# A decoder layer in one pipeline: another first batch, and another order of the steps in each slot

## The chip, the cores and the metric

One Trainium2 chip, one core of it. The metric is the device time of one execution in microseconds (us), the median of the runs shown; lower is better. Five engines of the core work side by side, each through its own list of instructions in order: PE (TensorE, matmuls), ACT (ScalarE), DVE (VectorE), POOL (GpSimd) and SP (SyncE, which here only issues DMA transfers). They wait for each other on semaphores.

## The reference

A decoder layer over x (16 batches of 256 tokens, 128 features) in three parts, each followed by a layer norm of x plus the part's result. All is float32.

1. A selective state space block: a projection to 256 channels and a gate of 256; a convolution over 4 taps, silu (u); a projection of u to dt (64), B (16) and C (16), each RMS-normalised; dt = softplus of a second projection. For each of 16 states n the recurrence h = exp(dt·A) h + dt·u·B runs over the tokens; y = sum over n of h·C, plus u·D, times silu(gate); an out projection.
2. Cross attention with 8 heads of 128 to 1024 keys (16 x 64 context tokens of 96 features), softmax over scores that are scaled by 1.5 about their mean.
3. A mixture of 8 experts (relu, squared), of which the two with the highest sigmoid weights count, their weights normalised to sum 1.

## The kernel before

Everything of one batch fits on the chip; the batches flow through one software pipeline. `run_pipeline` (line 86) calls each engine's `iteration(i)` for i = -3 to 17, the middle ones as a loop on the chip. In iteration i the attention of batch i is computed, and beside it the front (projections, convolution, dt) of batch i+2, the scans of batch i+1, the experts of batch i-1 and the last norm of batch i-2. An iteration has 8 slots h, one for each head (the head of slot h is h - 2). The pieces of all these batches are written out by hand in the order in which each engine is to do them; nothing else sets the order. So a piece waits for all that stand ahead of it in its engine's slot.

In a slot PE makes four `scores` (three one-pass matmuls into the banks `st[0]`, `st[1]` in turn), four `weigh` (exponentials times values into `gb`), and for the head three slots ahead `queries`, two `row_gaps` and two `row_sums`, from which ACT (`half_gap`) and DVE (`row_max`) find each row's largest score; `rows` (PE) and a copy by ACT (line 760) put it into the queries as one more row, so that ACT's `exp_scores` needs no shift. ACT's copies q_hi and q_all (lines 763, 766) free the bank `gaps`, which `queries` and `row_gaps` share. Slots 4 to 7 have a pair of experts each.

A state of the scan: ACT makes da (`decay`, two exponentials), POOL makes db (`drive`), both into rings of four; DVE scans them into the bank `state` (`scan`, line 974), multiplies by C there (`read_out`, line 982) and adds to `ysum` (`add_state`, line 988). The tables SCANS and DECAYS say which n stand in which slot. `ysum` begins as u·D (`start_sum`, POOL). After state 15 DVE multiplies by the gate (y, line 1056), PE projects (line 579), DVE normalises, PE transposes; then `queries` of the batch's first head can start in slot 7.

Iterations -2 and -1 have no attention. In them the layer of batch 0 runs up to its x1, and the weights are prepared once (`prepare`, ahead of iteration -1): PE multiplies query by key weights and value by out weights (`fold`), ACT and DVE split the results and the keys in a high and a low part (key_hi, key_lo, wqk_lo, w1_hi, w1_lo), and `first_values` (PE, line 422) with `keep_values` (ACT) make the 16 blocks of the projected values in slots 0 to 5 of iteration -1.

## Time and profile before

| what | value |
|---|---|
| median of 3 runs | 1405.41 us (1403.82 to 1406.41) |
| profiled execution | 1403.55 us, of which the span from first to last instruction is 1401.8 us |
| busy: PE, DVE, ACT, POOL | 1302.3, 1213.2, 1017.9, 626.2 us (93, 87, 73, 45% of the span) |
| mean granted clock of TensorE | 0.962 of full speed |
| HBM | 56 GB/s over the span |

Busy time counts the bars of an engine, and bars of PE overlap, as a matmul starts before the one ahead has ended. The granted clock is 1.00 at 2.4 GHz and 0.50 at 1.2 GHz. Line numbers (L974) are those of the kernel.

### The profile page before, as it was taken

To read this page: it belongs to the slowest core of one execution; us is meant where nothing else is said; L and a number is where in the kernel's file an instruction comes from. 1 tells how busy PE (TensorE), PEld (TensorE's weight loads), DVE (VectorE), ACT (ScalarE), POOL (GpSimd) and SP (SyncE) were. 2 spreads that over 40 slices of the span, in tenths; PEclk is the share of its full clock that TensorE was granted. 3 is DMA by queue.
4 is the path that set the end of the run, shared out by engine and by line. 5 is a ranking of instruction groups with operands and counts; after the bars stand their busy time and mean duration, and the time that the engine had idled before them with its cause. 6 is when DMAs were issued, how large, how long until landed. Compare 5 with 4: busy or idle time off the path is not lost.

```text
span 1401.8 us, 28031 instructions
## 1 busy us (share of the span) xinstructions
PE 1302.3 (93%) x8288; PEld 1116.3 (80%) x8288; DVE 1213.2 (87%) x2925; ACT 1017.9 (73%) x2282; POOL 626.2 (45%) x517
## 2 busy tenths in 40 slices
PE   4455999999999999999999999999999999999996
PEld 2223888889898888889898888989888888888885
DVE  3989799999999999999999999999999999895333
ACT  4455778788778788787878788787877887775542
POOL 2454544544454544554555535444545534540100
PEclk9665999999999999999999999999999999999997
DMA  5122111220212111211212111221112111110000
GB/s 187 38 91 67 55 45 62 69 66 31 73 61 71 61 37 65 67 65 38 64 60 71 61 41 61 67 65 50 62 50 71 61 39 61 65 35 1 5 1 8
DMA packets 32843, 78.83 MB, mean 56 GB/s; under 512 B 3824, under 2 KB 15408, under 8 KB 32784
## 3 DMA queue, kind: packets, MB, share of 16 engines
q1 hardware_dynamic: 32336, 77.90, 16.8%
q8 instruction: 30, 0.49, 0.1%
q10 hardware_dynamic: 448, 0.20, 0.1%
q14 instruction: 29, 0.24, 0.1%
HBM read 75.46 MB, written 2.62 MB: 56 GB/s over the span
## 4 chain that ended last, share of the span: by engine, by line
PE 74%; DVE 16%; issue 6%; ACT 2%; DMA 1%; DVEq 0%; POOL 0%; SPq 0%; ACTq 0%; POOLq 0%
PE gb L452 27%; PE st L437 7%; PE st L438 7%; PE st L439 7%; DVE state L974 5%; PE gaps L466 5%; PE fb L507 4%; PE sums L476 4%; DVE state L982 3%; DVE ysum L988 2%; DVE vz L1025 2%; PE mb L636 1%; PE fb L492 1%; PE gaps L518 1%; PE sums L526 1%
## 5 line engine op out<-in xcount | busy, mean ns | idle before, releaser
L452 PE MATMUL gb<-vals,p_t 128*128 128x128 f32 x4096 | 525.3, 276 | 2.8 <-DVE acc L1086 2.4
L452 PEld LDWEIGHTS gb<-vals,p_t 128*128 128x128 f32 x4096 | 503.0, 192 | 28.6 <-issue 12.3
L863 POOL TENSOR_TENSOR db<-dtu,b_all 128x512 f32<-128x512 f32 x256 | 357.9, 1411 | 74.0 <-DVE state L974 63.5
L974 DVE TENSOR_TENSOR_SCAN state<-da,db 128x512 f32<-128x512 f32 x256 | 335.1, 1309 | 13.0 <-POOL db L863 4.1
L679 ACT ACTIVATE p_t<-st 128x512 f32<-128x512 f32 x512 | 301.9, 591 | 35.0 <-PE st L439 34.2
L888 POOL TENSOR_TENSOR q_lo<-q_all,q_hi 96x256 fp32r<-96x256 f32 x128 | 109.0, 852 | 360.6 <-ACT q_all L766 360.6
L437 PE MATMUL st<-q_hi,key_hi 97*128 97x512 f32 x512 | 230.8, 451 | 9.3 <-ACT p_t L679 9.3
L688 ACT ACTIVATE da<-dt,a_neg 128x256 f32<-128x256 f32 (+1 forms) x512 | 229.5, 500 | 1.4 <-POOL dt L901 1.2
L718 ACT ACTIVATE w<-gaps 128x512 f32<-128x512 f32 x256 | 152.8, 597 | 78.4 <-PE gaps L466 78.4
L438 PE MATMUL st<-q_lo,key_hi 97*128 97x512 f32 x512 | 203.3, 397 | 0.0
L439 PE MATMUL st<-q_hi,key_lo 97*128 97x512 f32 x512 | 202.3, 395 | 0.0
L996 DVE CUSTOM_DVE_ANT_0 larger<-sums,w 128x512 f32<-128x512 f32 x256 | 175.4, 685 | 19.5 <-PE sums L476 19.5
L982 DVE TENSOR_TENSOR state<-state,c_all 128x512 f32<-128x512 f32 x256 | 177.3, 692 | 8.4
L988 DVE TENSOR_TENSOR ysum<-ysum,state 128x512 f32<-128x512 f32 x256 | 175.4, 685 | 7.6
L760 ACT ACTIVATE q_hi<-sums 1x256 fp32r<-1x256 f32 x128 | 48.3, 377 | 136.7 <-PE sums L526 135.8
L466 PE MATMUL gaps<-key_gap,q_hi 96*128 96x512 f32 x256 | 119.2, 466 | 4.9 <-ACT q_all L766 3.9
L439 PEld LDWEIGHTS st<-q_hi,key_lo 97*128 97x128 f32 x512 | 96.6, 189 | 23.0
L437 PEld LDWEIGHTS st<-q_hi,key_hi 97*128 97x128 f32 x512 | 97.8, 191 | 19.6 <-ACT p_t L679 11.7
L438 PEld LDWEIGHTS st<-q_lo,key_hi 97*128 97x128 f32 x512 | 97.9, 191 | 9.2
L476 PE MATMUL sums<-key_sum,q_hi 96*128 96x512 f32 x256 | 104.3, 407 | 0.5 <-DVE mx L996 0.5
L466 PEld LDWEIGHTS gaps<-key_gap,q_hi 96*128 96x128 f32 x256 | 48.5, 190 | 50.9 <-ACT w L718 16.1
L878 POOL TENSOR_TENSOR step_w<-step_e,step_w 128x512 f32<-128x512 f32 x16 | 25.8, 1615 | 124.0 <-DVE step_w L1063 124.0
(147 smaller groups left out, 1897.4 us busy)
## 6 DMA issues: line engine op xcount, KB each, us to landing
b_all<-bc_rows SPq DMA_DIRECT2D x64, 512.0 KB, 3.6
c_all<-bc_rows SPq DMA_DIRECT2D x64, 512.0 KB, 4.9
x_t<-in_x_t SPq DMA_DIRECT2D x16, 128.0 KB, 2.0
x_tok<-in_x SPq DMA_DIRECT2D x16, 128.0 KB, 4.6
out<-out_tok SPq DMA_DIRECT2D x16, 128.0 KB, 1.8
w<-in_w SPq DMA_DIRECT2D x2, 512.0 KB, 9.4
p_t<-in_wq_t SPq DMA_DIRECT2D x1, 512.0 KB, 6.1
p_t<-in_wo SPq DMA_DIRECT2D x1, 512.0 KB, 7.5
```

Source lines behind the costliest of these rows:

```text
L437: mm(st[c % 2][:, :], key_hi[:, ks], hi, start=True, stop=False)
L438: mm(st[c % 2][:, :], key_hi[:, ks], lo, start=False, stop=False)
L439: mm(st[c % 2][:, :], key_lo[:, ks], hi, start=False, stop=True).then_inc(st_full, 1)
L452: m = mm(gb[:, k:k + H], p_t[:, kt, a, 128 * qt:128 * qt + 128], vals[:, kt, 2 * (h // 2) + a, :], start=kt == 0 and k == 0, stop=kt == KT ...
L466: mm(gaps[:, :], q_hi[0:CD, h, 128 * qt:128 * qt + 128], key_gap[:, :], start=True, stop=True).then_inc(gaps_full, 1)
L679: fn(p_t[:, CH * (h % 2) + c, :, :], st[c % 2][:, :].rearrange("p (a q) -> p a q", a=2), ACT.Exp).then_inc(p_ready, 1)
L688: m = fn(da[:, n % RING, ct, t], dt[:, ct, t], ACT.Exp, scale=a_neg[:, ct, n:n + 1])
L863: tt(db[:, n % RING], dtu[:, :, :], b_all[:, n % HALF:n % HALF + 1, :].to_broadcast([128, CT, L]), ALU.mult).then_inc(db_ready, 1)
L974: v.tensor_tensor_scan(state[:, :], da[:, n % RING].rearrange("p c t -> p (c t)"), db[:, n % RING].rearrange("p c t -> p (c t)"), 0.0, ALU ...
L982: v.tensor_tensor(states, states, c_all[:, n % HALF:n % HALF + 1, :].to_broadcast([128, CT, L]), ALU.mult).then_inc(hc_ready, 1)
L988: v.tensor_tensor(ysum[:, :, :], ysum[:, :, :], state[:, :].rearrange("p (c t) -> p c t", c=CT), ALU.add).then_inc(ysum_done, 1)
L996: v.tensor_tensor_reduce(larger[:, KEYS // 2 * qt:KEYS // 2 * (qt + 1)], sums[:, :], spread[:, qt, :], 0.5, LOWEST, ALU.add, ALU.max, mx[: ...
```

## The change

For batch 0 alone: DVE doesn't add the states to `ysum`. It reads state n-1 after scan n, into one of eight pieces of p_t (still unused), the scans use the banks `state` and `fb` in turn, and PE sums the 16 pieces and the skip into `gb` by multiplying with the identity (`first_sum`, `first_skip`). DVE makes dt and dtu itself (`first_steps`), which POOL does for the other batches. The preparation of the weights is split: what needs only the keys and w1 (loaded first, `key_loads`) runs in slots 2 to 4 of iteration -2, PE's `fold` in slot 4 of iteration -2, `low_queries` after y. For batch 1 the scans stand in other slots (`SECOND_SCANS`): 4 to 7 move out of iteration -1 and slots 0, 1 of iteration 0, and slots 2 to 5 have three each.

In all iterations the pieces inside a slot stand in another order. On PE `queries` moves to the head of the slot (slot 7 excepted), the two `weigh` of the head before come together behind `rows`. On ACT the second decay moves to the head, the first exponential ahead of q_hi, the third decay ahead of the experts' square. On DVE the routing's second half, the normalisations and the convolution's halves move; on POOL u moves ahead of q_lo.

```diff
+SECOND_SCANS = {(-1, 6): (None, None, 0), (-1, 7): (1, None, None), (0, 0): (2, None, None), (0, 1): (3, None, None), (0, 2): (4, 5, 6), (0, 3): (7, 8, 9), (0, 4): (10, 11, 12), (0, 5): (13, 14, 15)}
+SECOND_DECAYS = {(-1, 6): (None, 0, 1), (-1, 7): (2, None, None), (0, 0): (3, None, None), (0, 1): (4, None, None), (0, 2): (5, 6, 7), (0, 3): (8, 9, 10), (0, 4): (11, 12, 13), (0, 5): (14, 15, None)}
...
+def first_added(h):
+    return [n - 1 for n in SCANS[(h - 1) % HEADS] if n] + [N - 1] * (h == FIRST)
...
+        key_loads = [(ident[:, :], d["ident"]), (ctx_t[:, :], d["ctx_t"]), (w1[:, :], d["w1"])]
...
@@ PE @@
+            def first_sum(n):
+                pe.wait_ge(hc_ready, n + 1)
+                mm(gb[:, :], ident[:, :], hc_first(n).rearrange("p c t -> p (c t)"), start=n == 0, stop=False).then_inc(ysum_done, 1)
+            def first_skip():
+                pe.wait_ge(skip_ready, 1)
+                mm(gb[:, :], ident[:, :], ysum[:, :, :].rearrange("p c t -> p (c t)"), start=False, stop=True).then_inc(first_summed, 1)
...
+                    if at(i, -2) and h == 4:
+                        fold()
+                    if valid_head(g + LEAD) and h < HEADS - 1:
+                        queries(i, g, h, nh)
+                    if at(i, -1) and h < FIRST:
+                        for k in value_parts(h):
+                            first_values(k)
+                    if valid(jf) and h == 3:
...
...
                     if valid_head(g):
                         scores(g, hd, 0)
                     if valid_head(g + 2):
                         rows(g + 2)
+                    if at(i, -2) and h == 7 or at(i, -1) and h <= FIRST:
+                        for n in first_added(h):
+                            first_sum(n)
+                        if h == FIRST:
+                            first_skip()
+                    if valid_head(g - 1):
+                        weigh(g - 1, (hd - 1) % HEADS, 2, pairs)
                     if valid_head(g + LEAD) and h == HEADS - 1:
                         queries(i, g, h, nh)
                     if valid_head(g - 1):
                         weigh(g - 1, (hd - 1) % HEADS, 3, pairs)
+                    if valid(jf) and h == 0:
+                        pe.wait_ge(mb_drained, front_base(jf) + 1)
+                        for ct in range(CT):
+                            m = mm(mb[:, L * ct:L * ct + L], in_w[:, I + 128 * ct:I + 128 * ct + 128], x_t[:, :], start=True, stop=True)
+                        m.then_inc(mb_full, 1)
                     if valid_head(g + LEAD) and h < HEADS - 1:
                         row_gaps(g + LEAD, nh, 0)
...
                     if valid_head(g + LEAD) and h < HEADS - 1:
                         row_sums(g + LEAD, nh, 0)
...
                     if valid(jf) and h == 2:
                         pe.wait_ge(u_ready, jf + 1)
...
+                    if valid_head(g):
+                        scores(g, hd, 1)
...
-            run_pipeline(pe, iteration, fold)
+            run_pipeline(pe, iteration)
...
@@ ACT @@
+                    decay_part(0)
+                    if valid(jf) and h == 2:
+                        act.wait_ge(sg_log_ready, jf + 1)
+                        fn(sg[:, :, :], sg[:, :, :], ACT.Exp).then_inc(sg_ready, 1)
+                    decay_part(1)
...
+                    if valid_head(g):
+                        exp_scores(g, hd, 0)
                     if valid_head(g + LEAD):
                         act.wait_ge(q_full, g + LEAD + 1)
                         fn(q_hi[0:CD, nh, :], gaps[0:CD, 0:L], ACT.Copy).then_inc(q_hi_ready, 1)
...
                     if valid_head(g):
                         exp_scores(g, hd, 1)
-                    decay_part(1)
+                    if experts:
+                        hidden_relu(je, p)
+                    decay_part(2)
                     if valid(jf) and h == 0:
...
                         fn(vz[:, CT:2 * CT, :], mb[:, :].rearrange("p (c t) -> p c t", c=CT), ACT.Copy).then_inc(mb_drained, 1)
                     if experts:
                         square(je, p)
...
                     if valid_head(g):
                         exp_scores(g, hd, 3)
...
+                    if valid(jf) and h == 2:
+                        act.wait_ge(mb_full, front_base(jf) + 3)
+                        fn(xd_sq[:, :], mb[0:G3, 0:L], ACT.Square).then_inc(xd_sq_ready, 1)
+                        fn(xd[:, :], mb[0:G3, 0:L], ACT.Copy).then_inc(mb_drained, 1)
...
@@ POOL @@
                     drive_part(1)
+                    if valid(jf) and h == 2:
+                        channels(jf)
                     drive_part(2)
+                    if valid(jf) and h == 5 and not at(jf, 0):
+                        pool.wait_ge(step_w_ready, jf + 1)
...
@@ DVE @@
+            def low_queries():
                 dve.wait_ge(wqk_hi_set, 1)
                 v.tensor_tensor(wqk_lo[:, :, :], wqk[:, :, :], wqk_hi[:, :, :].bitcast(F32), ALU.subtract).then_inc(wqk_lo_set, 1)
...
+            def first_steps():
+                dve.wait_ge(step_w_ready, 1)
+                v.tensor_tensor(step_w[:, :, :], step_e[:, :, :], step_w[:, :, :], ALU.subtract).then_inc(step_r_ready, 1)
+                dve.wait_ge(step_r_ready, 1)
+                v.tensor_tensor(dt[:, :, :], step_s[:, :, :], step_w[:, :, :], ALU.add).then_inc(dt_ready, 1)
+                dve.wait_ge(dt_ready, 1)
+                dve.wait_ge(u_ready, 1)
+                v.tensor_tensor(dtu[:, :, :], dt[:, :, :], u[:, :, :], ALU.mult).then_inc(dtu_ready, 1)
...
+                if at(js, 0):
+                    if n >= 2:
+                        dve.wait_ge(hc_ready, n - 1)
+                elif due(past := N * js + n):
...
+                    if n >= KT:
+                        dve.wait_ge(ysum_done, n - KT + 1)
...
                     def read_part(k):
-                        if valid(jd) and SCANS[h][k] is not None:
-                            read_out(jd, SCANS[h][k])
+                        if at(jd, 0) and ns[k] is not None:
+                            if ns[k]:
+                                read_out(0, ns[k] - 1)
+                            if ns[k] == N - 1:
+                                read_out(0, N - 1)
+                        elif valid(jd) and ns[k] is not None:
+                            read_out(jd, ns[k])
                     def add_part(k):
-                        if valid(jd) and SCANS[h][k] is not None:
-                            add_state(jd, SCANS[h][k])
+                        if valid(jd) and ns[k] is not None and not at(jd, 0):
+                            add_state(jd, ns[k])
...
+                    if at(i, -2) and h == 2:
+                        key_pairs()
                     scan_part(0)
...
+                    if at(i, -2) and h == 4:
+                        low_keys()
+                        shifted_weights()
                     if valid(js) and h == 6:
...
+                        if at(js, 0):
+                            dve.wait_ge(first_summed, 1)
+                            v.tensor_tensor(y[:, :, :], gb[:, :].rearrange("p (c t) -> p c t", c=CT), gate[:, :, :], ALU.mult).then_inc(y_ready, 1)
+                            low_queries()
...
                     add_part(2)
+                    if valid(jo) and h == 1:
+                        if due(past := 16 * jo):
+                            dve.wait_ge(out_stored, past)
+                        normalise(2, jo, out_tok, acc2)
+                    if valid(jf) and h == 0:
+                        convolve(jf, (2, 3))
```

## Rows read from the trace of the kernel before

**Rows 1.** Timeline: y, first queries, first weights (start us, duration us, engine, line, instruction).

```profile
98.66 1.27 DVE L1056 TENSOR_TENSOR y<-ysum,gate 128x512 f32<-128x512 f32 x1
...
107.56 0.53 PE L518 MATMUL gaps<-x_hi,wqk_hi 128*96 128x256 f32 x1 [2.38 <-DVE x_lo L1052]
...
141.19 1.91 PE L452 MATMUL gb<-vals,p_t 128*128 128x128 f32 x8
```

**Rows 2.** Windows, prologue: stretch, length, busy of PE, PEld, DVE, ACT, POOL, clock, DMA.

```profile
105.00:140.00 35.00, 20.23 (x49) 12.26 (x49) 32.98 (x60) 19.04 (x43) 16.61 (x14) 0.50 0.20 67
```

**Rows 3.** Windows of single periods: one in the middle, one as the scans end.

```profile
674.81:753.38 78.57, 77.69 (x517) 68.04 (x515) 74.02 (x184) 62.43 (x142) 38.82 (x32) 1.00 0.18 59
...
1224.70:1303.30 78.60, 77.61 (x517) 66.92 (x515) 55.18 (x155) 49.94 (x113) 19.98 (x18) 1.00 0.05 16
```

**Rows 4.** Timeline of PE and ACT in slot 1 of a steady iteration.

```profile
674.75 0.38 ACT L760 ACTIVATE q_hi<-sums 1x256 fp32r<-1x256 f32 x1 [1.48 <-PE sums L526]
...
674.93 1.05 PE L452 MATMUL gb<-vals,p_t 128*128 128x128 f32 x8
...
675.43 0.37 ACT L766 ACTIVATE q_all<-gaps 96x256 f32<-96x256 f32 x1
...
675.95 0.47 PE L466 MATMUL gaps<-key_gap,q_hi 96*128 96x512 f32 x1
...
676.50 0.40 PE L437 MATMUL st<-q_hi,key_hi 97*128 97x512 f32 x1
...
676.73 0.40 PE L438 MATMUL st<-q_lo,key_hi 97*128 97x512 f32 x1
...
678.15 1.05 PE L452 MATMUL gb<-vals,p_t 128*128 128x128 f32 x8
...
679.93 0.49 PE L437 MATMUL st<-q_hi,key_hi 97*128 97x512 f32 x1 [0.73 <-ACT p_t L679]
...
681.04 0.90 ACT L688 ACTIVATE da<-dt,a_neg 128x256 f32<-128x256 f32 x2
...
681.84 0.60 ACT L679 ACTIVATE p_t<-st 128x512 f32<-128x512 f32 x1
```

**Rows 5.** Chain of waits in a steady period (start us, us, what); first and last DVE piece.

```profile
750.70 0.22 DVE vz L1025
...
765.69 0.35 DVE acc L1086
```

**Rows 6.** Timeline of DVE in the first batch.

```profile
45.40 1.21 DVE L965 TENSOR_TENSOR vals<-p_t 128x1016 f32<-128x1016 f32 x1
...
50.77 1.22 DVE L974 TENSOR_TENSOR_SCAN state<-da,db 128x512 f32<-128x512 f32 x1
...
83.09 1.23 DVE L974 TENSOR_TENSOR_SCAN state<-da,db 128x512 f32<-128x512 f32 x1
...
85.16 0.69 DVE L988 TENSOR_TENSOR ysum<-ysum,state 128x512 f32<-128x512 f32 x1
...
85.98 1.23 DVE L974 TENSOR_TENSOR_SCAN state<-da,db 128x512 f32<-128x512 f32 x1
```

**Rows 7.** Timeline of POOL in the first batch.

```profile
29.25 1.27 POOL L904 TENSOR_TENSOR dtu<-dt,u 128x512 f32<-128x512 f32 x1
```

**Rows 8.** Timeline of PE: first_values, four half products in each row.

```profile
51.08 3.78 PE L422 MATMUL st<-late,larger 96*128 96x512 f32 x4 [0.69 <-ACT late L666]
...
57.31 1.98 PE L422 MATMUL st<-late,larger 96*128 96x512 f32 x4 [1.23 <-ACT vals L674]
```

**Rows 9.** Windows around these two (columns as in rows 2).

```profile
51.00:54.00 3.00, 2.92 (x4) 1.37 (x5) 2.86 (x4) 1.76 (x4) 1.89 (x1) 0.50 0.00 0
...
57.00:60.00 3.00, 1.98 (x4) 0.68 (x4) 3.00 (x3) 1.53 (x4) 2.83 (x3) 1.00 0.20 46
```

**Rows 10.** One line of the kernel, all its instructions (shortest, median, longest ns).

```profile
L1025 DVE SCALAR_TENSOR_TENSOR vz<-hs,chan,vz x96: 468/474/1483, 8.4 to 1145.7; 128x256 f32<-128x256 f32 x96
```

**Rows 11.** Window of slot 4 of iteration 0 (columns as in rows 2).

```profile
155.06:163.41 8.35, 8.35 (x54) 7.12 (x54) 7.56 (x17) 6.22 (x15) 2.37 (x2) 1.00 0.37 126
```

More of the change, by code:

```diff
@@ L293, in decoder @@
         ysum_done = sem("ysum_done")
+        first_summed = sem("first_summed")
         y_ready = sem("y_ready")
@@ L351, in other_weights @@
             def other_weights():
+                for dst, src in key_loads:
+                    sp.dma_start(dst, src).then_inc(keys_loaded, 16)
                 for dst, src in other_loads:
@@ L536, in iteration @@
                     experts = valid(je) and h in EXPERT_SLOTS
+                    if at(i, -2) and h == 4:
[5 more added lines that the diff above has]
+                            first_values(k)
+                    if at(i, 0) and h == 0:
+                        folded()
+                    if valid(jf) and h == 3:
+                        pe.wait_ge(xd_sq_ready, jf + 1)
+                        pe.wait_ge(mb_drained, front_base(jf) + 3)
+                        mm(mb[0:G3, 0:L], group_mean[:, :], xd_sq[:, :], start=True, stop=True).then_inc(mb_full, 1)
                     if valid(js) and h == 7:
@@ L581, in iteration @@
                         m.then_inc(mb_full, 1)
-                    if valid(jf) and h == 0:
-                        pe.wait_ge(mb_drained, front_base(jf) + 1)
-                        for ct in range(CT):
-                            m = mm(mb[:, L * ct:L * ct + L], in_w[:, I + 128 * ct:I + 128 * ct + 128], x_t[:, :], start=True, stop=True)
-                        m.then_inc(mb_full, 1)
-                    if valid_head(g + LEAD) and h == HEADS - 1:
-                        row_gaps(g + LEAD, nh, 1)
-                    if experts and (p == 0 or not last(je)):
-                        expert_hidden(je, p)
-                    if valid_head(g):
-                        scores(g, hd, 2)
-                    if valid_head(g):
-                        weigh(g, hd, 0, pairs)
+                    if valid_head(g + LEAD) and h == HEADS - 1:
+                        row_gaps(g + LEAD, nh, 0)
                     if valid(jf) and h == 2:
@@ L627, in iteration @@
                         m.then_inc(fb_full, 1)
-                    if experts:
-                        if last(je) and p < PAIRS - 1:
-                            expert_hidden(je, p + 1)
-                        expert_outs(je, p)
                     if valid(jf) and h == 3:
```

274 lines of the change are left out of this document (136 added, 138 removed).

## The prediction, made before the change was run

> **What bounds the kernel now.** I read the busy shares by stage first, then one repeat of the steady period, then the timeline inside it, and last the chain of waits. The run has three parts. Before the first weighted sum of values (L452) at 141.19 us [rows 1] DVE is the busy engine: in the 35 us from 105 on it works 32.98 us, PE 20.23 at a granted clock of 0.50 [rows 2]. The prologue is DVE's. From then on the program repeats every 78.57 us with PE busy 77.69 and DVE 74.02 [rows 3]. The end, after the last head, is a chain of small steps, whose order hardly changes.
>
> PE's 99% hides something. A score matmul (L437) takes 0.40 us by its bar, but the next starts 0.23 us after it [rows 4]. By such start-to-start steps (0.234 for 512 columns of one pass, 0.112 for the 128-column halves of L452, 0.118 and 0.216 for 256 columns) the matmuls of one period come to 74.7 us, so 3.7 us of each period are stalls. The Trainium skill (Perfetto Trace Analysis, opening note) calls matmul busy time a bad measure of closeness to the limit, because matmuls are pipelined; the trace agrees, 0.40 against 0.23. By the busy share only 0.9 us a period could be won, by the steps 3.7.
>
> Where they lie, in the slot at 674 us: L452 begins at 674.93, its eight steps need 0.9, yet row_gaps starts 1.02 later, waiting for ACT's copy q_all (0.37 from 675.43) [rows 4]. This 0.13 to 0.2 us comes in each of the eight slots: 1.6 us. In the same slot L437 starts 1.78 us after the L452 group at 678.15 that needs 0.9, because ACT's exponential (p_t) is late [rows 4]: 0.9 us. Weights that wait for DVE's acc cost 0.3; the other 0.9 is small. The chain of waits runs through DVE without a break from the convolution at 750.70 to the acc at 765.69 [rows 5]: DVE is the second bound. It spends some 3 us of a period waiting, so it could do the period in about 75.5. In the period in which the scans run out, DVE is busy 55.18 us and the period is still 78.60 [rows 3]: mainly the order on PE and ACT sets it.
>
> **First batch.** One state of batch 0 now takes 2.89 us on DVE (scan at 83.09, next at 85.98), of which the add into ysum, from 85.16, is 0.82 [rows 6]. Sixteen adds removed: 13.1 us. The read moves behind the next scan, into another bank, at the same cost. The weight preparation between 45.40 and 50.77 [rows 6], 5.4 us, goes into waits of the first 30 us, where DVE, ACT and POOL stand for a round trip each; only low_queries (about 1.0) comes back, beside the out projection. Of the three POOL steps that make dt and dtu (dtu 1.27 [rows 7], the other two alike) DVE does three at 0.69, the length of an add [rows 6]: 0.58 each, 1.7 less a wait, 1.4. That takes 18.9 us off DVE.
>
> It doesn't all come through. PE must now do 16 state sums and the skip beside 16 value products, all of one shape, and in one order. Four half products took 3.78 us at clock 0.50 and 1.98 at 1.00 [rows 8, 9], so one product costs 1.9 or 1.0, 33 of them 62 or 33 us, against some 44 us between the folded weights (about 39 us, as I walk it) and y. I take the fast level: PE had it from 57 us with 1.98 of 3 us busy [rows 9], and here it has more to do. By the Trainium skill (TensorE: Matmul & The Clock Gate, What's actually happening) the slow clock is the default and activity lifts it; the rows at both levels agree, and by it this stretch would be paid at 1.0. Walking the order at that level, two waits appear: z-gate's input stands behind sums 0 to 2, which holds ACT and so decay 6, about 3 us; and x_proj stands behind value 7 and sums 4 to 6, ACT waits for it with xd_sq, and decay 11 is late, about 6 us. Against these 9 us, batch 1's convolution meets less of POOL's backlog: one step of it takes 0.47 us in the median and 1.48 at worst [rows 10], so its eight steps are 3.5 us or twice that, and I credit 4.5; with old idles of 1.5 that is 6. So 18.9 - 9 + 6: y moves from 98.66 to about 83, and the first queries from 107.56 [rows 1] to 90.5. **-17 us.** Bounds: -19 - 6 = -25 if neither wait appears, -2 if PE stays at the slow level and the 29 us of it show by half.
>
> **The second batch's scans.** From the first queries to the first weights are 33.6 us [rows 1], with 9 scans. Four (n = 4 to 7) move behind it: 11.6 us of DVE at 2.89 each. But each of these slots has a round trip queries, copies, gaps, sums, two row maxima, of about 5.6 us when DVE is free, and slot 0 has the convolution: I take **-7.5**. Then slots 2 to 5 of iteration 0 get three scans each instead of two on average. They have no experts yet; one is 8.35 us long with DVE busy 7.56 [rows 11]. Four such slots have some 6.5 us of DVE to spare, the scans bring 11.6: **+5**, as the row maxima at the end of each slot are now late for PE. POOL shares these slots, so +9 at worst, +2 at best.
>
> **The order in a slot, every period.** What PE does is the same, and a switch between one-pass and two-pass matmuls costs nothing by the starts, so splitting or joining the groups is free. I walk one slot from PE's first instruction. Queries now come first (0.35), then scores 0 (0.70), rows (0.17), then both halves of the old head's weights, 1.79: row_gaps wants q_all at 3.01. ACT gets the rows at 1.43, copies 0.28, does the first exponential 0.48, then q_hi and q_all 0.65, and PE sees it 0.14 later: 2.98. The 0.2 us stall goes, if ACT is free at 1.43. Before, ACT had 1.48 us idle there [rows 4]; now the second decay (a pair takes 0.80 until the next starts, 681.04 to 681.84 [rows 4]) fills it. By the walk the stalls are then 1.0 in slot 1 (sigma's chain still sits before the exponential), 0.4 to 0.6 in slot 2 (decays 9, 10 and the sg exponential ahead of the row: q_all 0.4 late; u on POOL just in time because it moved ahead of q_lo), 0.25 in slot 3, 0.45 in slot 6 (decay between relu and square), 0.1 in slot 7, none in 0, 4 and 5: 2.4 instead of 3.7. DVE must follow: the rows are wanted 0.5 us earlier in the slot, and the final normalisation (0.5) moved behind the row maximum that gates them in slot 1. SP issues the same loads, w1 third instead of twelfth (the fold waits for all of them and found them landed at 25.7 us before); its waits on hc_ready are met earlier. DVE gives perhaps the greater part of the 1.3: I take **-1.1 us a period**, times 15 periods' worth of slots from 172 to 1366 us: **-17**. Bounds: -2.5 a period (-37) if the remaining stalls overlap with DVE's waits; +2 (+30) if the bars' full lengths count on ACT (0.90 for a pair, 0.59 for an exponential), since then it reaches the row late in slots 1, 2, 3 and 6.
>
> **Sum.** The profiled execution took 1403.55 us (span 1401.8). 1403.55 - 17 - 7.5 + 5 - 17 = 1367; the median of the runs is 1.9 above it, so 1369.
>
> **Rivals.**
> *DVE holds the period.* For it: its unbroken 15 us in the chain [rows 5] and 74 of 78.6 busy [rows 3]; against it: the equal period with DVE at 55. Only the prologue's 19.5 remain: 1386.
> *The fuller head of the slot makes ACT late (the slower side).* Place: the row copy in slots 1, 2, 3 and 6, where two decays, or decays and sigma's exponential, now stand ahead of it, and a decay there waits for a scan that DVE ends about when the slot begins (scan 7 for decay 10). Behind it wait exponential 0, q_all and so row_gaps. It decides from +1.3 us a period, which eats the 19.5; at +2, 1405.4 - 19.5 + 30 = 1416. Against it: ACT's idle of 1.48 at this place.
> *PE becomes the bound of the first batch* at the slow clock, because its gaps keep the clock low as between 105 and 140 us (20.23 of 35 us busy at 0.50 [rows 2]): the gain of 17 shrinks to 2: 1384.
> *The change doesn't do what it says*: DVE waits for the sums, and the order nets nothing; 1402 to 1408.
>
> **How the numbers follow.** Forecast 0.56 (own range 1355 to 1382), DVE's period 0.16, PE's first batch 0.10, no change 0.05, slower 0.13. The range leaves out the slower case, no change, and about 0.02 below: 1348 to 1392. Faster 0.82, same 0.05, slower 0.13; 0.2%, 2.8 us, is about what a measurement can tell here.
>
> **What the profile after would show.** Right: the first L452 near 117 us (141.19 before); y of batch 0 near 83; no DVE adds before it; DVE waiting for decays 6 and 11; periods near 77.5; L452 to row_gaps about 0.9. Slots 2 to 5 of iteration 0 about 1 us longer each. Wrong: a period at or above 78.5, PE waiting for q_all by 0.4 us in most slots (ACT late), PE at 0.50 through 40 to 80 us with DVE waiting for ysum_done. It would be wrong by most if ACT's head of the slot is worth more than the stalls it removes, as that counts fifteen times.

## The result and the profile after

1456.18 us median (1455.82 to 1457.46, 4 runs) against 1404.91 before (4 runs): ratio 1.0368, 95% interval 1.0354 to 1.0382. The change makes the kernel 51 us slower, where 36 faster was forecast. The profiled execution has a span of 1454.7 us.

The first batch did what it was to do. From the timeline of after, PE, DVE (the lines that answer to [rows 1]):

```profile
84.23 0.69 DVE L1154 TENSOR_TENSOR y<-gb,gate 128x512 f32<-128x512 f32 x1 [2.41 <-PE gb L455]
91.64 0.53 PE L560 MATMUL gaps<-x_hi,wqk_hi 128*96 128x256 f32 x1 [2.38 <-DVE x_lo L1140]
119.53 1.05 PE L494 MATMUL gb<-vals,p_t 128*128 128x128 f32 x8
```

y stands 14.4 us earlier, the first queries 15.9, the first weights 21.7. The out projections of batches 0 and 1 begin at 84.97 and 159.82 (99.98 and 177.14 before), so 17.3 us are won when the steady periods begin. All the loss is in those. From one out projection to the next, the periods on the way into and inside the loop on the chip take 81.68, 86.68, 85.83, 86.70 and so on to 85.39; before, each took 78.5 to 78.6. The periods just outside the loop differ from before by half a microsecond (79.41 where before had 78.90, 79.31 where it had 79.80).

The page of after names the place. Line, engine, operation, count, then busy and mean ns, then idle time in front and what ended it; and the queue on which code arrives (packets, MB, share):

```profile
q14 instruction: 74, 0.61, 0.1%
...
L494 PE MATMUL gb<-vals,p_t 128*128 128x128 f32 x4096 | 543.8, 282 | 42.9 <-DVE acc L1186 42.9
...
L1050 DVE TENSOR_TENSOR_SCAN state<-da,db 128x512 f32<-128x512 f32 x248 | 337.7, 1362 | 70.4 <-issue 59.9
```

DVE stands 59.9 us, in 9 gaps of about 6.65, in front of a scan, "issue": it waits for nothing that the profile shows. The loop runs ten times, so it has 9 back-edges. The timelines of DVE and PE at one of them:

```profile
847.94 0.68 DVE L1069 TENSOR_TENSOR ysum<-ysum,state 128x512 f32<-128x512 f32 x1
854.91 1.23 DVE L1050 TENSOR_TENSOR_SCAN state<-da,db 128x512 f32<-128x512 f32 x1 [6.30 <-issue]
...
857.65 2.08 PE L494 MATMUL gb<-vals,p_t 128*128 128x128 f32 x8 [4.37 <-DVE acc L1186]
...
859.95 0.63 PE L480 MATMUL st<-q_lo,key_hi 97*128 97x512 f32 x1
```

The stretch behind it in the view by windows (columns as in [rows 2]), and the queue of code in the gap itself, from 848.6 to 854.9:

```profile
857.60:861.60 4.00, 3.95 (x14) 3.57 (x15) 3.90 (x16) 0.56 (x2) 0.00 (x0) 0.50 0.00 0
...
q14 instruction: 2, 0.02, 1.2%
```

The last addition of one pass through the loop ends at 848.6, the first scan of the next starts 6.3 later. PE, whose weights wait for DVE's acc, stands 4.37, and then has 4 us at the granted clock of 0.50, with bars of 0.63 where the same matmul otherwise has 0.40. The queue of code has 74 packets of 8.2 KB where before had 29: 45 more, 5 for each of the 9 back-edges, of which two fall into the gap. Asked for the stretch from 441 to 1110 us, the DMA view of before shows no packet of code at all; the one of after, from 490 to 1170, shows 39.

### The profile page after: what moved, and what is told of

Same layout as the page of the kernel before. It is cut to its first block and busy times, and to the rows that moved or that the text cites. A ratio compares the mean times of both kernels' runs of the same rounds, so it can differ in the third digit from the quotient of the medians.

```text
span 1454.7 us, 28081 instructions
## 1 busy us (share of the span) xinstructions
PE 1333.0 (92%) x8322; PEld 1143.5 (79%) x8322; DVE 1225.7 (84%) x2912; ACT 1009.8 (69%) x2282; POOL 607.8 (42%) x514
## 5 line engine op out<-in xcount | busy, mean ns | idle before, releaser
L494 PE MATMUL gb<-vals,p_t 128*128 128x128 f32 x4096 | 543.8, 282 | 42.9 <-DVE acc L1186 42.9
L494 PEld LDWEIGHTS gb<-vals,p_t 128*128 128x128 f32 x4096 | 517.3, 197 | 63.6 <-DVE acc L1186 46.5
L922 POOL TENSOR_TENSOR db<-dtu,b_all 128x512 f32<-128x512 f32 x256 | 342.8, 1351 | 149.7 <-DVE state L1050 76.8
L1050 DVE TENSOR_TENSOR_SCAN state<-da,db 128x512 f32<-128x512 f32 x248 | 337.7, 1362 | 70.4 <-issue 59.9
L734 ACT ACTIVATE p_t<-st 128x512 f32<-128x512 f32 x512 | 294.5, 596 | 93.9 <-PE st L481 90.6
L951 POOL TENSOR_TENSOR q_lo<-q_all,q_hi 96x256 fp32r<-96x256 f32 x128 | 103.7, 810 | 321.5 <-ACT q_all L826 320.3
L479 PE MATMUL st<-q_hi,key_hi 97*128 97x512 f32 x512 | 226.0, 441 | 9.5 <-ACT p_t L734 9.5
L1063 DVE TENSOR_TENSOR state<-state,c_all 128x512 f32<-128x512 f32 x240 | 166.1, 692 | 6.9
L1069 DVE TENSOR_TENSOR ysum<-ysum,state 128x512 f32<-128x512 f32 x240 | 164.2, 684 | 6.9 <-DVE state L1063 0.5
L518 PE MATMUL sums<-key_sum,q_hi 96*128 96x512 f32 x256 | 109.8, 429 | 0.9 <-DVE mx L1077 0.7
L1269 DVE SCALAR_TENSOR_TENSOR acc<-fb,top_w,acc 128x128 f32<-128x128 f32 x210 | 63.7, 345 | 9.1 <-PE fb L549 6.7
```

Source lines behind the costliest of these rows:

```text
L479: mm(st[c % 2][:, :], key_hi[:, ks], hi, start=True, stop=False)
L494: m = mm(gb[:, k:k + H], p_t[:, kt, a, 128 * qt:128 * qt + 128], vals[:, kt, 2 * (h // 2) + a, :], start=kt == 0 and k == 0, stop=kt == KT ...
L734: fn(p_t[:, CH * (h % 2) + c, :, :], st[c % 2][:, :].rearrange("p (a q) -> p a q", a=2), ACT.Exp).then_inc(p_ready, 1)
L922: tt(db[:, n % RING], dtu[:, :, :], b_all[:, n % HALF:n % HALF + 1, :].to_broadcast([128, CT, L]), ALU.mult).then_inc(db_ready, 1)
L1050: v.tensor_tensor_scan((fb if at(js, 0) and n % 2 else state)[:, :], da[:, n % RING].rearrange("p c t -> p (c t)"), db[:, n % RING].rearra ...
L1063: v.tensor_tensor(hc_first(n) if at(js, 0) else states, states, c_all[:, n % HALF:n % HALF + 1, :].to_broadcast([128, CT, L]), ALU.mult).t ...
```

## Experiments: where the loop of DVE lies

Theory: the new order doesn't stall DVE; its code has to be fetched again at each back-edge, because the loop begins at another place of DVE's program than before. Counted in the built programs, DVE has 828 instructions ahead of its loop (842 before), 328 in it (328 before). Rival: the first scan of an iteration waits for something late under the new order.

**pad14**: 14 instructions that do nothing useful, ahead of DVE's first wait.

```diff
+            for k in range(14):
+                ms(spare[:, k:k + 1], 0.0)
             dve.wait_ge(chan_loaded, 16)
```

> The changed kernel with 14 one-element writes (to a spare tile) added to DVE before its first wait; nothing else. The changed kernel's DVE program has 14 instructions fewer ahead of its loop than the one before (828 against 842), while the loop has 328 in both; the writes bring the loop back to the place it had. Placement theory: the 9 gaps of DVE of about 6.6 us at the loop's back-edge come from code that has to be fetched again because of where the loop lies; here they go, the instruction queue q14 falls from 74 packets to about 29, and the time falls by 9 periods x 7 us = 63 to about 1390. Order theory: the gaps come from what the first scan of an iteration waits for under the new order; they stay, q14 stays near 74, time 1456 to 1458.

Measured 1397.7 us (1396.27 to 1398.79), ratio to before 0.9947 (0.9929 to 0.9965): 58.5 us below the changed kernel. The page, and DVE at the same step of the loop:

```profile
q14 instruction: 29, 0.24, 0.1%
```

```profile
813.78 0.68 DVE L1072 TENSOR_TENSOR ysum<-ysum,state 128x512 f32<-128x512 f32 x1
814.49 1.48 DVE L1053 TENSOR_TENSOR_SCAN state<-da,db 128x512 f32<-128x512 f32 x1
```

The scan starts 0.03 us after the addition ends, the 45 packets are gone. The order of the work is the changed kernel's to the last step, so the rival falls. 58.5 us over 9 back-edges is 6.5 each, about the length of a gap. That is not because nothing hid it: PE stood for 4.37 us of the 6.3, and the 4 us at half clock behind it cost some 2 (an estimate from the two clocks).

**unrolled**: the same loop written out on DVE alone.

```diff
-            run_pipeline(dve, iteration)
+            for i in range(-3, B + 2):
+                iteration(i)
```

> The changed kernel with DVE's loop written out (no branch on DVE; the same order of work). Placement theory: no back-edge, so no gap of 6 us ahead of a first scan; q14 has more packets, spread over the run and fetched ahead; about 1390, a little less or more as register work goes and code streams. Order theory: the gaps stay, 1450 to 1458.

1397.86 us (1393.0 to 1399.55). 46 packets of code, spread over the run; the idle time in front of the scans is 11.9 us in all instead of 70.4. The written-out code arrived in time where the jump back waited.

**before_pad64**: the kernel before, with 64 such writes.

```diff
+            for k in range(64):
+                ms(spare[:, k:k + 1], 0.0)
             dve.wait_ge(chan_loaded, 16)
```

> The kernel before with 64 one-element writes added to DVE before its first wait; nothing else. Placement theory: the loop of DVE moves by half of one 8 KB packet of code, to a place where it no longer stays loaded; gaps of about 6 us at each back-edge appear in the old order too, q14 rises from 29 to about 74 packets, and the time goes to about 1405 + 63, and some 4 us for the writes themselves: 1468 to 1473. If it falls on a place that is good as well, 1405 to 1410. Order theory: 1405 to 1410 and no new packets.

1452.27 us, ratio 1.0340 (1.0317 to 1.0363): 48 us lost with not one step of the work changed. Its page, and the scan in the view by lines:

```profile
q14 instruction: 75, 0.61, 0.1%
```

```profile
L977 DVE TENSOR_TENSOR_SCAN state<-da,db 128x512 f32<-128x512 f32 x256 | 337.6, 1319 | 53.1 <-issue 30.6 <-POOL db L864 13.3 <-DVE ysum L991 1.0
```

The queue has 46 packets more than before. The loss is less than the 63 us forecast because the gaps are shorter: nine of 4.3 to 4.6 us, each ahead of the first scan of a pass (the view puts two of them down to POOL). In the one from 850.2 to 854.7 one packet arrives, where the changed kernel's gap had two:

```profile
q14 instruction: 1, 0.01, 1.2%
```

**pad142**: pad14 with 128 writes more.

> pad14 with 128 writes more ahead of DVE's loop. If packets of 128 instructions are what counts, the loop has the same place within a packet as in pad14: about 30 packets on q14, no gap of 6 us, and 1398 plus at most 9 for the writes themselves, 1398 to 1407. If it is the length of the program ahead of the loop (the further, the worse), or any other step: q14 near 75 packets and 1455 or more.

1398.36 us, 30 packets, no gaps. So 842 and 970 instructions ahead of the loop are good places, 828 and 906 bad ones, as they would be if 128 instructions brought the same place back.

The Trainium skill (Runtime: NRT & Kernel Launch, Instruction fetch mechanics) says that code streams in sequence through a small buffer, and that a jump to code outside it waits for a fetch. The gaps and the packets in them agree. By that section's 256 instructions in a block of 16 KiB, a packet of this queue, measured at half that, holds an estimated 128. A loop of 328 would then lie on three or four packets, depending on where it begins. That this one packet decides is an argument from these numbers; the exact border, and why a back-edge brings five packets and not one, is not shown. What is shown: the place alone costs 48 to 58 us.

**pad14_norm** tests a smaller suspect: SP stores a batch and only then loads the rows b, c of states 12 to 15, and the changed order makes the store later.

```diff
+                    if valid(jo) and h == 1: ... normalise(2, jo, out_tok, acc2)
                     if valid(js) and h == 6:
                         normalise(0, js, x1, res1)
...
-                    if valid(jo) and h == 1: ... normalise(2, jo, out_tok, acc2)
```

> pad14 with the final normalisation (normalise(2), which lets SP store the batch and then load the b and c rows of states 12 to 15) put back ahead of the last scan of slot 1 on DVE. Late-rows theory: SP's store, and behind it the rows, come some microseconds later in the new order and POOL's db waits 64 us for them in all; here that wait falls to under 10 us and the time is 5 to 15 us below pad14. Rival: the wait lies beside other work, as the states 12 to 15 are scanned three slots later; no difference above 0.2 percent.

1398.54 us against 1397.7: no difference. POOL's wait for the rows fell from 64.1 to 35.4 us and nobody needed it.

## Experiments: the first batch and the order apart

**first_alone** has the reworked first batch and second scans, and from iteration 1 on the old order on all four engines; **order_alone** is the kernel before with the new order from iteration 1 on. Both have 842 instructions ahead of DVE's loop.

```diff
+            def either(i):
+                (iteration if isinstance(i, int) and i < 1 else iteration_other)(i)
-            run_pipeline(pe, iteration)
+            run_pipeline(pe, either)
```

> The changed kernel with the 14 writes of pad14, and from iteration 1 on the old order of the steps on all four engines: the reworked first batch and the second batch's scans alone. If, as the traces of pad14 and of before say (out projection of batch 1 at 160.8 against 177.1, steady periods 79.06 against 78.55), the first batch is worth 16 to 17 and the new order costs 0.5 a period and now and then 1.3 more: 1387 to 1389, faster than every kernel so far. If the prologue's gain is given back at the end: 1397 to 1404.

1388.79 us, ratio 0.9894 (0.9881 to 0.9907): the first batch is worth 15 us, and this is the fastest of the kernels here that do the whole work.

> The kernel before with the new order on all four engines from iteration 1 on; DVE's program as long ahead of its loop as before (842), so no code is fetched again. Order costs: 1404 + 15 periods x 0.5 + some single periods 1.3 longer: 1410 to 1416. By the prediction's own term for the order: 1404 - 17 = 1387.

1413.59 us, ratio 1.0073 (1.0061 to 1.0085): the order costs 9.8 us. The three parts, -15.0, +9.8 and +58.5, come to +53.3, against +51.3 measured.

One steady period of order_alone and of first_alone in the view by windows (us, then busy and count of PE, PEld, DVE, ACT, POOL, granted clock, DMA):

```profile
806.70:885.85 79.15, 77.81 (x515) 68.34 (x514) 75.90 (x183) 61.79 (x141) 37.48 (x33) 1.00 0.18 58
```

```profile
786.30:864.82 78.52, 77.67 (x516) 67.93 (x515) 74.03 (x184) 62.38 (x141) 38.84 (x33) 1.00 0.18 59
```

0.63 us a period. Now what PE itself waited for in these periods, from the view of waits (who waits, for whom, us in total, times, longest). First first_alone, whose order is the old one; the same view of a period of before has the same sums, line for line:

```profile
PEld gaps L509 <- ACT w L889: 1.6, 8, 0.3
...
PEld st L480 <- ACT p_t L850: 0.9, 1, 0.9
PE st L480 <- ACT p_t L850: 0.7, 1, 0.7
...
PEld sums L569 <- DVE mx L1376: 0.5, 2, 0.3
PEld fb L790 <- ACT x_t L1110: 0.2, 1, 0.2
PEld fb L550 <- ACT late L880: 0.2, 1, 0.2
PE gb L495 <- DVE acc L1637: 0.2, 1, 0.2
```

No wait for q_all is in the list, but the list can't show one this short: it holds the idle time between bars, and the bars of PE overlap. The starts show it. In [rows 4] row_gaps starts at 675.95, 0.15 behind the end of ACT's copy q_all (675.43 and 0.37); in all eight slots of that period, and of first_alone's, it starts 0.14 to 0.15 behind that copy, whatever else the slot holds. From the last step of the weights to row_gaps pass some 0.24 us where weights follow each other at 0.112, which makes 1.00 us a period. Then order_alone:

```profile
PEld sums L526 <- DVE mx L1307: 1.3, 2, 0.8
PEld gaps L466 <- ACT w L842: 1.0, 5, 0.3
PEld st L437 <- ACT p_t L803: 0.9, 1, 0.9
PE st L437 <- ACT p_t L803: 0.7, 1, 0.7
PEld fb L507 <- ACT late L833: 0.5, 1, 0.5
...
PE sums L526 <- DVE mx L1307: 0.3, 1, 0.3
PEld sums L476 <- DVE mx L1307: 0.3, 1, 0.3
```

One slot of order_alone, slot 5:

```profile
872.54 0.36 PE L518 MATMUL gaps<-x_hi,wqk_hi 128*96 128x256 f32 x1
...
873.83 2.00 PE L452 MATMUL gb<-vals,p_t 128*128 128x128 f32 x16
874.03 0.38 ACT L1017 ACTIVATE q_hi<-sums 1x256 fp32r<-1x256 f32 x1 [0.48 <-PE sums L526]
874.43 0.60 ACT L803 ACTIVATE p_t<-st 128x512 f32<-128x512 f32 x1
...
875.18 0.38 ACT L1025 ACTIVATE q_all<-gaps 96x256 f32<-96x256 f32 x1
875.71 0.47 PE L466 MATMUL gaps<-key_gap,q_hi 96*128 96x512 f32 x1
```

Here too row_gaps starts 0.15 behind the end of q_all, and so it does in seven of the eight slots: the wait is 0.82 us a period by the same measure, where it was 1.00. The wait for the exponential of slot 1 (p_t) is untouched, the waits for DVE's row maxima (mx) have grown from 0.5 to 1.3 and have reached the matmuls, and the experts' wait for ACT (late) has grown. Gone is the wait for DVE's acc, 0.32 by the starts. DVE and PE of order_alone in slots 2 and 3:

```profile
851.90 0.67 DVE L1293 TENSOR_TENSOR state<-state,c_all 128x512 f32<-128x512 f32 x1
852.61 0.69 DVE L1299 TENSOR_TENSOR ysum<-ysum,state 128x512 f32<-128x512 f32 x1
853.22 0.69 DVE L1307 CUSTOM_DVE_ANT_0 larger<-sums,w 128x512 f32<-128x512 f32 x1
...
853.83 2.05 DVE L1285 TENSOR_TENSOR_SCAN state<-da,db 128x512 f32<-128x512 f32 x1
...
853.97 0.39 PE L526 MATMUL sums<-ident_r,mx 128*97 128x128 f32 x2 [0.33 <-DVE mx L1307]
```

DVE works without a break from 838 on; the row maximum at 853.22 is only its turn then, and the rows on PE wait for it. By the starts the waits for mx are 0.25 and 0.48 us (0.03 in all before) and those for late 0.3 (none before). So the order took away 0.5 us a period at acc and q_all and brought 1.0 at mx and late: a net 0.5 of its 0.63.

## Experiments: why the order costs

Theories: rows (the new order asks for the row maxima before DVE has them); port (POOL's products beside DVE's scans lengthen them: in pad14 what goes beyond the scans' and normalisations' short form is 3.3 us a period, 1.3 before); ACT's fuller head of the slot, a rival of the prediction.

**One engine undone.** pad14, with one engine's old order from iteration 1 on (`either` on that engine alone).

> pad14 with POOL's order alone as before from iteration 1 on. Port theory: DVE's scans and normalisations of pad14 are lengthened where they lie beside POOL's products (3.29 us of a period above their short form, 1.31 before); it is POOL's new order that brings them together, and here the excess falls to about 1.3 and the period to 78 or less, 1380 to 1388. Rows theory: it is PE's asking for the row maxima earlier (waits of 0.24, 0.46 and at times 1.0 ahead of rows); nothing changes here, 1396 to 1400, or it gets worse.

> pad14 with PE's order alone as before from iteration 1 on. Rows theory: the waits ahead of rows go (rows stand behind the weights' third group again), the wait of row_gaps for q_all comes back at 0.1 to 0.2 a slot; a period of about 78.5, 1388 to 1391. Port theory: DVE's excess stays at 3.3 us, the period stays at 79 or above: 1396 or more.

> pad14 (1397.7) with DVE's order alone as before from iteration 1 on. If DVE's own new order makes its row maxima late: 1388 to 1395. If the four orders belong together, as old_pool and old_pe say: well above pad14, 1410 to 1460.

1430.25, 1450.78 and 1396.88 us. The first two tell no theory apart: they make new waits. In old_pool PE waits 2.1 us in each period for u, which POOL now makes too late for the new place of the x projection; in old_pe the queries come late for ACT's new order, and PE waits for q_hi and q_all in all eight slots (4.9 and 3.6 us). The orders of PE, ACT and POOL belong together. DVE's own order makes no difference to be measured (1396.88 against 1397.7).

**rows_later**: in order_alone, the rows behind the third group of weights.

```diff
-                    if valid_head(g + 2):
-                        rows(g + 2)
                     if valid_head(g - 1):
                         weigh(g - 1, (hd - 1) % HEADS, 2, pairs)
+                    if valid_head(g + 2):
+                        rows(g + 2)
```

> order_alone with one step of PE's order undone: the rows (ident_r times mx) of each slot stand behind the third group of weights again, 0.9 us later. Rows theory: the waits of PE for DVE's mx in slots 2 and 3 of order_alone (0.25 and 0.48 us) go, and the period falls from 79.16 to 78.4 or 78.5: 1402 to 1405. Port theory: what is late on DVE is late for the next consumer too; less than half of it comes back, 1409 to 1414. A third way: ACT copies the row first, so a later row holds the exponential and q_all, and the time rises above 1414.

1480.65 us: the third way, and far beyond it. The waits for mx go, but ACT copies the row first in its slot, so everything behind that copy comes later: in a period PE waits 6.3 us for q_hi and 5.1 for q_all (7 times each). A step of PE can't be moved alone past a step that ACT has in a fixed place.

**light_old, light_new**: two products of POOL cut to 8 of 256 columns, in before and in order_alone. These two kernels, and the light ones below, leave out the rest of that work.

```diff
-                tt(db[:, n % RING], dtu[:, :, :], b_all[:, n % HALF:n % HALF + 1, :].to_broadcast([128, CT, L]), ALU.mult).then_inc(db_ready, 1)
+                tt(db[:, n % RING, :, 0:8], dtu[:, :, 0:8], b_all[:, n % HALF:n % HALF + 1, 0:8].to_broadcast([128, CT, 8]), ALU.mult).then_inc(db_ready, 1)
...
-                        tt(q_lo[0:CD, nh, :], q_all[:, nh % 2, :], q_hi[0:CD, nh, :].bitcast(F32), ALU.subtract).then_inc(q_lo_ready, 1)
+                        tt(q_lo[0:CD, nh, 0:8], q_all[:, nh % 2, 0:8], q_hi[0:CD, nh, 0:8].bitcast(F32), ALU.subtract).then_inc(q_lo_ready, 1)
```

> The kernel before with POOL's two commonest products, db and q_lo, computed on 8 of 256 columns alone (the rest of db and q_lo stays at the zero of a first fill), in the old order. POOL then holds the memory beside DVE's scans less. Both theories: DVE's excess falls from 1.31 by a little, as it comes from dt and dtu there; the period stays at 78.3 to 78.6, as PE and ACT set it: 1398 to 1404, the first batch perhaps 3 less.

> The same two products cut to 8 columns in order_alone (old first batch, new order). Port theory: the excess of DVE falls from 2.94 us a period to about 1.1, the row maxima come in time, and the new order is at least as fast as the old one in the same cut: period 78.3 or less, 1385 to 1402. Rows theory: the order itself asks too early, so the waits for mx stay and the period is still about 0.5 above light_old's: 1407 to 1413.

1391.6 and 1398.21 us; periods 78.35 and 79.06. DVE's excess is 0.67 us a period in both, and the new order is still 0.7 a period slower. The lengthening is real: a scan takes 1.23 us alone and 2.05 in the fence above, where POOL makes db until 854.78. The Trainium skill (SBUF — State Buffer, SBUF: two separate sides) has DVE and GpSimd share one pair of ports, and the trace agrees. But it isn't what the order costs, so the port theory falls for this order. The times themselves missed what was written: both first batches became 7 to 8 us faster.

**dve_light_old, dve_light_new**: DVE's multiplication by c and its addition cut to 8 columns.

```diff
-                v.tensor_tensor(states, states, c_all[:, n % HALF:n % HALF + 1, :].to_broadcast([128, CT, L]), ALU.mult).then_inc(hc_ready, 1)
+                v.tensor_tensor(states[:, :, 0:8], states[:, :, 0:8], c_all[:, n % HALF:n % HALF + 1, 0:8].to_broadcast([128, CT, 8]), ALU.mult).then_inc(hc_ready, 1)
...
-                v.tensor_tensor(ysum[:, :, :], ysum[:, :, :], state[:, :].rearrange("p (c t) -> p c t", c=CT), ALU.add).then_inc(ysum_done, 1)
+                v.tensor_tensor(ysum[:, :, 0:8], ysum[:, :, 0:8], state[:, :].rearrange("p (c t) -> p c t", c=CT)[:, :, 0:8], ALU.add).then_inc(ysum_done, 1)
```

> The kernel before with DVE's multiplication by c and its addition into ysum done on 8 of 256 columns alone (the other columns of ysum keep the skip), so that DVE has some 18 us less to do in a period; old order. All theories: PE and ACT set the old order's period, so it falls little, from 78.55 to 77.5 to 78.4; the first batch is about 20 faster: 1365 to 1385.

> The same cut in order_alone (old first batch, new order). DVE-can't-follow theory: the waits for mx go, and what the new order was to win on PE and ACT shows: a period 0.5 to 1.1 below that of dve_light_old, so 7 to 16 us faster than it. PE-and-ACT theory: the new order itself is the slower one, its period is still 0.3 to 0.7 above that of dve_light_old, 5 to 10 us slower.

1379.93 and 1390.77 us; periods 77.97 and 78.86. With DVE never late the new order is slower still, by 0.9. PE's waits in a period of dve_light_new:

```profile
PEld gaps L466 <- ACT w L842: 1.0, 5, 0.3
PEld gaps L466 <- ACT q_hi L1022: 0.9, 2, 0.6
PEld st L437 <- ACT p_t L803: 0.9, 1, 0.9
...
PE st L437 <- ACT p_t L803: 0.7, 1, 0.7
...
PE gaps L466 <- ACT q_all L1025: 0.6, 2, 0.4
PEld fb L507 <- ACT late L833: 0.5, 1, 0.5
```

mx is gone from the list, and in slots 2 and 3 a longer wait for ACT's q_hi and q_all has taken its place: 0.56 and 0.38 us by the starts, where order_alone has 0.23 and 0.05 and the old order with light DVE 0.12 to 0.13 in each slot. So in these two slots DVE and ACT are both late, one behind the other, and freeing one shows the other.

**decay_back, decay_back_light**: ACT's second decay behind exponential 1 again, in order_alone and in dve_light_new.

```diff
-                    decay_part(1)
...
                     if valid_head(g):
                         exp_scores(g, hd, 1)
+                    decay_part(1)
```

> order_alone (1413.6, period 79.16) with one step of ACT's order undone: the second decay of a slot stands behind exponential 1 again, not at the head of the slot. If ACT's head and DVE's row maxima each hold slots 2 and 3, one behind the other: PE still waits for mx there, the period falls by at most 0.3, 1409 to 1414. If ACT's head alone made the order slow: 78.4 and 1400 to 1404. If the later decays make the scans wait, and so the row maxima later still: above 1416.

> The same step undone in dve_light_new (1390.8, period 78.86), where DVE has 18 us less to do. ACT's-head theory: PE's waits for q_all in slots 2 and 3 (0.45 and 0.38) fall below 0.15, the period to 78.0 to 78.3, 1378 to 1384. If these waits come from something else ahead of q_all (sigma's exponential, the row), the period stays at 78.7 or above, 1388 to 1392.

1435.24 and 1400.8 us: worse in both, the first by the third way of its text, the second beyond all that was written. Of the two waits for q_all in dve_light_new one goes and one stays (0.4); but the decay now stands ahead of the experts' relu and square, and PE waits for the experts' input instead, 2.1 us in two slots (0.5 before). In decay_back the waits for mx grew as well, from 1.3 to 1.9. ACT's 0.8 us pair costs something in each of the places that were tried.

**queries_early** takes one idea of the new order into the best kernel: queries ahead of the scores on PE, q_hi and q_all ahead of the row on ACT.

```diff
+                    if valid_head(g + LEAD) and h < HEADS - 1:
+                        queries(i, g, h, nh)
                     if valid_head(g):
                         scores(g, hd, 0)
...
-                    if valid_head(g + 2):
+                    if valid_head(g + 2) and h == HEADS - 1:
                         act.wait_ge(row_full, g + 3)
...
+                    if valid_head(g + 2) and h < HEADS - 1:
+                        act.wait_ge(row_full, g + 3)
```

> first_alone (the best so far, 1388.8) with one idea of the new order alone: in slots 0 to 6 PE issues the queries ahead of the first scores, and ACT copies q_hi and q_all ahead of the row. The wait of row_gaps for q_all, 0.13 us in each of 8 slots in first_alone, goes. If PE's stalls set the period: about 1.0 a period less, 77.5, and 1373 to 1377. If DVE holds the period: 1386 to 1390. If the row, now behind two copies, makes the exponential late: above 1392.

1434.44 us, 45.7 above first_alone: above 1392, but not by a late exponential (PE waits for p_t as it did). The wait for q_all did go: in seven of the eight slots row_gaps starts 0.86 us after the weights instead of 1.02, with the copy long done, as here.

```profile
876.47 0.37 ACT L1071 ACTIVATE q_all<-gaps 96x256 f32<-96x256 f32 x1
876.83 1.11 PE L495 MATMUL gb<-vals,p_t 128*128 128x128 f32 x8
877.69 0.48 PE L509 MATMUL gaps<-key_gap,q_hi 96*128 96x512 f32 x1
```

What it won was lost many times over at one place of each period, in slot 2:

```profile
853.46 0.73 POOL L1268 TENSOR_TENSOR q_lo<-q_all,q_hi 96x256 fp32r<-96x256 f32 x1 [3.15 <-ACT q_all L1071]
854.22 3.56 DVE L1352 TENSOR_TENSOR_SCAN state<-da,db 128x512 f32<-128x512 f32 x1
```

With q_all earlier, POOL's q_lo, u and db run from 853.46 to 856.68, and the scan that starts among them takes 3.56 us; first_alone's scan in this place started 0.15 ahead of q_lo and took 1.23. Behind the scan stands DVE's acc, for which PE waits 3.0 us. Such a scan and such a wait come in 13 periods, some 39 of the 45.7 us. The rows show the two together; no run took POOL's products away there. ACT, too, now waits up to 2.9 us at a time for the queries (91.3 in the run).

What stays open: which single pair of steps in the new order costs most of its 0.63 us. Undoing PE's or POOL's share, or one step of PE's or ACT's, gave a slower kernel each time.

## Why the prediction was wrong, step by step

*What bounds the kernel.* The two bounds, DVE in the first batch and PE's order from then on, hold. That the old order's periods have waits to win, a short one for q_all in every slot among them, holds too. That the new order wins them doesn't.

*First batch, -17: right as a sum, its terms not.* y at 84.23 (about 83 forecast), first queries 91.64 (90.5). For both batches together -19.5 stood in the sum; first_alone has -15 in the median, and -19 in the profiled span (1382.5 against 1401.8), its fastest run. The terms give 15.9 for y; the 1.1 more for the queries has no term. PE's granted clock is 0.67 in the mean from 40 to 60 us and 1.00 from 60 to 80, so the fast level that was chosen held for most of the products; the view by windows of after, against [rows 9]:

```profile
40.00:60.00 20.00, 16.28 (x26) 7.12 (x27) 18.61 (x22) 11.64 (x25) 13.35 (x10) 0.67 0.21 66
60.00:80.00 20.00, 18.79 (x49) 8.51 (x48) 16.54 (x16) 13.85 (x30) 10.95 (x8) 1.00 0.35 107
```

Of DVE's two waits for decays, put at 9 us, 3.2 came. The credit for the convolution came as named: all six of batch 1's steps of [rows 10] take 0.47 us, where three took 1.48 before. But DVE waits 2.41 us for the sums ahead of y, and the scans take 1.50 and 1.71 us in the mean, by bank, where they took 1.47. That the misses offset each other was luck.

*Second batch, -7.5 and +5: near.* From first queries to first weights 27.9 us (33.6 before), -5.7; at the next out projection 17.3 of the 21.7 are left, so 4.4 were given back.

*The order, -1.1 a period, -17: wrong; +0.6 a period, +9.8.* The ledger of the stalls was right in its largest term: row_gaps does wait for q_all in each of the eight slots of before, 1.0 us a period by the starts, or 1.3 by the 0.16 a slot that queries_early won, where 1.6 was booked. The step that failed is in the walk: "The 0.2 us stall goes, if ACT is free at 1.43." It had PE see q_all at 2.98 and want it at 3.01, a margin of 0.03. In slot 5 of order_alone, counted from PE's first query at 872.54, ACT's row copy starts at 1.49 and the exponential 0.40 behind it, where the walk had 1.43 and 0.28; q_all ends at 3.02, and row_gaps starts at 3.17. So ACT is late in seven of the eight slots, also in 4 and 5, which the walk had free, and the wait shrinks from 1.00 to 0.82 us a period by the starts.

Two more errors lie in "2.4 instead of 3.7". The ledger's "other 0.9", called small, is in the 3.7 and not in the walk's 2.4; like with like the ledger's own figures are 2.4 against 2.8, which left 0.4 to win and not 1.3. And "DVE must follow" named a wait and gave it no price: the rows wait for mx 0.25 and 0.48 us in slots 2 and 3. The waits that the walk did list came about: slot 1 (p_t, 0.9), slots 2 and 3, and slot 6 (the experts, 0.2 where 0.45 was written).

*The rivals.* None of them is what happened. "The fuller head of the slot" is the nearest for the order: slower by less than half of its +2 a period, with DVE's maximum beside ACT's lateness. "DVE holds the period" is refuted by the pair with light DVE, whose periods fell by only 0.6 and 0.3.

*What wasn't in the prediction at all: +58.5.* The sum has no term for it: it priced work and waits for work, and not the instructions themselves. The change takes 14 instructions out of DVE's program ahead of its loop, and that alone outweighs everything else. With this repaired the changed kernel is at 1397.7, still above the range's upper end of 1392; with the order also left out, 1388.8.

## What to carry to other kernels

Before pricing an edit near a loop on the chip, count the instructions that each engine has ahead of the loop and in it, look for the packets of code in the DMA view of the loop's stretch, and treat an "issue" gap that comes once per pass as a fetch: here the cure was 14 idle instructions. On an engine whose bars overlap, read short waits from the starts: a matmul that begins at a fixed distance behind another engine's end, slot after slot, waits for it, though the list of waits doesn't have it. Compare waits with waits only, and distrust a margin of 0.03 us in a walk of 3. Where four engines' orders are written by hand against each other, a piece of one engine's order can't be judged alone; an edit with two independent halves should be run as two.

## What the runs showed of the hardware

A jump back over 328 instructions of DVE was free with 842 or 970 instructions ahead of the loop and cost about 6.5 us with 828 (5 packets of 8.2 KB each time, two of them in the gap); with 906 the gaps were 4.3 to 4.6 us (one packet in the gap looked at) and the whole kernel lost 48 us. The same code unrolled, 46 packets, ran as fast as the loop at a good place (1397.86 and 1397.7).

After a gap in which it stood 4.37 us, PE had the granted clock of 0.50 for the next 4 us. PE's row_gaps started 0.14 to 0.15 us behind the end of the ACT copy that released it, in every slot of a period of before. A scan of 128x512 on DVE took 1.23 us alone, 2.05 beside POOL's db and 3.56 beside three of POOL's products.
